# Last phase of an attention-plus-experts kernel: turned rows read back from DRAM, the residual added by GpSimd

### What is the reference?

```python
x = x + xattn(ctx_768, layernorm(x), mask, ...)      # (64, 128, 256)
n1 = layernorm(x)
x = x + mixed_experts(n1) + shared(n1)
# shared(n1) = (silu(n1 @ shared_gate.T) * (n1 @ shared_up.T)) @ shared_down.T
# mixed_experts: per row, the weighted sum of its 4 chosen experts' outputs
```

### What was edited?

All 32 units now keep their n1T in DRAM during attention. In the last phase the 24 later units load it into a ring of three buffers instead of normalising and turning again, and GpSimd does the add of `x1`, except for the last unit. The statistics `mr` are no longer kept.

```diff
-    n1T_kept = nc.dram_tensor("n1T_kept", [EARLY, P, 2 * D], fp32).ap()
+    n1T_kept = nc.dram_tensor("n1T_kept", [UNITS, P, 2 * D], fp32).ap()
-        mr = sb("mr", [P, NB, 2])
+        spare_n1T = sb("spare_n1T", [P, 2 * D])
-        esum, e2 = part(2, D), part(2, 2, D)
+        esum, e2 = part(2, 2, D), part(2, 2, D)
+        n1T_ring = [spare_n1T[:, :], late_set[0], late_set[1]]
+        def sums_by(u):
+            return (u - EARLY) * (UNITS + 1) // (UNITS - EARLY + 1)
...
 # SyncE
-                if (s + -2).exists() and s.n - 2 < EARLY:
+                if (s + -2).exists():
                     save_n1T(s + -2)
             spread_rows(Unit(UNITS // 2 - 1, 0))
+            save_n1T(Unit(UNITS // 2 - 1, 0))
             sp.wait_ge(y_done, NB)
             load_experts(below_wo, E)
...
+            save_n1T(Unit(UNITS // 2 - 1, 1))
...
+            def load_late_n1T(u):
+                ge(sp, sgu_full, 2 * (u - 2))
+                sp.dma_start(n1T_ring[(u - EARLY) % 3], n1T_kept[u]).then_inc(late_n1T_in[(u - EARLY) % 3], 16)
+            load_late_n1T(EARLY)
+            sp.wait_ge(dn_full, TILES)
+            load_late_n1T(EARLY + 1)
+            load_late_n1T(EARLY + 2)
             for n in range(SLOTS):
                 sp.wait_ge(y_out[n], 16 * ((TILES - 1 - n) // SLOTS + 1))
-            sp.wait_ge(dn_full, TILES)
...
             for v in range(ER_DEPTH):
                 load_er(v)
+            ahead = EARLY + 3
             for v in range(UNITS - 1):
+                while ahead < UNITS and sums_by(ahead - 2) <= v:
+                    load_late_n1T(ahead)
+                    ahead += 1
                 if v + ER_DEPTH < UNITS:
                     load_er(v + ER_DEPTH)
                 store(v)
...
 # GpSimd
+            def sum_all(v):
+                pool.wait_ge(dD, v + 1)
+                pool.wait_ge(sx_done, 2 * v + 2)
+                ge(pool, stored[v % 2], 16 * (v // 2))
+                pool.tensor_tensor(res[:, v % 2], esum[:, v % 2], x1[:, at(2 * v, 2), :], ALU.add).then_inc(res_done, 1)
+            for v in range(UNITS - 1):
+                sum_all(v)
...
 # TensorE
-            shared_turn(EARLY)
             for u in range(EARLY, UNITS + 1):
                 if u < UNITS:
                     shared_up(u, 0)
-                if u + 1 < UNITS:
-                    shared_turn(u + 1)
-                if u < UNITS:
                     shared_up(u, 1)
                 if u >= EARLY + 1:
                     shared_down(u - 1)
...
 # in shared_up
-                    pe.wait_ge(nt_ev, u - EARLY + 1)
+                    pe.wait_ge(late_n1T_in[(u - EARLY) % 3], 16 * ((u - EARLY) // 3 + 1))
...
 # ScalarE
-            norm_again(EARLY)
-            turned(EARLY)
             for u in range(EARLY, UNITS):
-                if u + 1 < UNITS:
-                    norm_again(u + 1)
                 shared_silu(u, 0)
-                if u + 1 < UNITS:
-                    turned(u + 1)
                 shared_silu(u, 1)
...
 # in n1_copy
-                ge(act, n1T_saved, 16 * upto(u.n, EARLY))
+                ge(act, n1T_saved, 16 * u.n)
...
 # VectorE
+                ge(dve, res_done, v - 1)
-                dve.tensor_tensor(esum, e2[:, :, 0, :], e2[:, :, 1, :], ALU.add).then_inc(dD, 1)
+                dve.tensor_tensor(esum[:, v % 2], e2[:, :, 0, :], e2[:, :, 1, :], ALU.add).then_inc(dD, 1)
-                while summed < (u - EARLY + 1) * (UNITS + 1) // (UNITS - EARLY + 1):
+                while summed < sums_by(u + 1):
                     sum_experts(summed)
-                    sum_all(summed)
                     summed += 1
```

More of the change, by code:

```diff
@@ L283, in build @@
         er_in = [sem(f"er_in{n}") for n in range(ER_DEPTH)]
-        nh, nt_full, nt_ev = sem("nh"), sem("nt_full"), sem("nt_ev")
+        late_n1T_in = [sem(f"late_n1T_in{n}") for n in range(3)]
         sgu_full, ssg_done, sh_done = sem("sgu_full"), sem("ssg_done"), sem("sh_done")
         sd_full, sx_done = sem("sd_full"), sem("sx_done")
-        dC, dD, res_done = sem("dC"), sem("dD"), sem("res_done")
+        dC, dD, res_done, last_done = sem("dC"), sem("dD"), sem("res_done"), sem("last_done")
         stored = [sem("stored0"), sem("stored1")]
@@ L352, in build @@
         up_banks = [[ps[0], ps[2]], [ps[3], ps[1]]]
-        def n1_of(u):
-            return late_set[0].rearrange("p (j n) -> p j n", j=2)
+        n1T_ring = [spare_n1T[:, :], late_set[0], late_set[1]]
+        def sums_by(u):
+            return (u - EARLY) * (UNITS + 1) // (UNITS - EARLY + 1)
         def n1T_of(u):
-            flat = early_n1T[:, u] if u < EARLY else late_set[1]
+            flat = early_n1T[:, u] if u < EARLY else n1T_ring[(u - EARLY) % 3]
             return flat.rearrange("p (k n) -> p k n", k=2)
@@ L472, in _ @@
                     load_experts(above - 1, above)
+                    sp.wait_ge(n1T_saved, 16 * UNITS)
                     sp.dma_start(w_dn[:, early:E], down[:, early:E]).then_inc(weights_l, 16)
+            def load_late_n1T(u):
[5 more added lines that the diff above has]
+            load_late_n1T(EARLY + 2)
             for n in range(SLOTS):
                 sp.wait_ge(y_out[n], 16 * ((TILES - 1 - n) // SLOTS + 1))
-            sp.wait_ge(dn_full, TILES)
             er_d = expert_out.rearrange("(b p k) n -> p b k n", p=P, k=TOPK)
@@ L495, in _ @@
                 store(v)
+            assert ahead == UNITS
             for j in range(2):
-                sp.wait_ge(res_done, UNITS + j)
+                sp.wait_ge(last_done, j + 1)
                 sp.dma_start(out_d[:, 2 * UNITS - 2 + j, :], res[:, 1, j, :]).then_inc(stored[1], 16)
@@ L888, in _ @@
             dbank = [psS[:, 0].rearrange("p a n -> p (a n)"), psS[:, 1].rearrange("p a n -> p (a n)")]
[L890 to L897, removed]
             def shared_up(u, mm):
@@ L1265, in _ @@
             in_order(step, UNITS)
[L1267 to L1279, removed]
             def shared_silu(u, mm):
@@ L1443, in norms @@
                 rsqrt(link, ra[:, lo:top], va[:, lo:top], ry[:, lo:top], rt[:, lo:top])
[L1444 to L1447, removed]
                 link(dve.scalar_tensor_tensor(nb[:, lo:hi], mv[:, lo:hi, 0], -1.0, ra[:, lo:hi], ALU.mult, ALU.mult))
@@ L1893, in sum_experts @@
                 dve.wait_ge(er_in[v % ER_DEPTH], 16 * (v // ER_DEPTH + 1))
+                ge(dve, dD, v)
                 four = er[:, v % ER_DEPTH]
@@ L1909, in sum_last @@
                     dve.wait_ge(sx_done, 2 * v + j + 1)
-                    dve.tensor_tensor(res[:, v % 2, j, :], esum[:, j, :], x1[:, 2 * v + j, :], ALU.add)\
-                       .then_inc(res_done, 1)
+                    dve.tensor_tensor(res[:, v % 2, j, :], esum[:, v % 2, j, :], x1[:, 2 * v + j, :], ALU.add)\
+                       .then_inc(last_done, 1)
             summed = 0
```

### What does the profiler show before the change?

One profiled execution on the slowest core, in us unless ns is written; L12 is line 12 of the kernel. 1 busy time (PEld: TensorE's weight loads), 2 busy tenths in 40 slices (PEclk: granted clock), 3 DMA queues, 4 the chain that ended last, 5 costly groups with the idle time before them and its releaser, 6 DMA issues.

```text
span 1341.5 us, 32944 instructions
## 1 busy us (share of the span) xinstructions
PE 1298.0 (97%) x8718; PEld 1043.2 (78%) x8718; DVE 972.0 (72%) x4498; ACT 1011.6 (75%) x2730; POOL 643.4 (48%) x724
## 2 busy tenths in 40 slices
PE   6999999999999999999979899999999999999997
PEld 4566676676676766766658799999999999988886
DVE  4578898888988988888887455555555555548887
ACT  4899999999999999999851566766776676653332
POOL 1113555555555555555455366666666666640000
PEclk8999999999999999999989899999999999999999
DMA  8234645535545445454487655555655555438896
GB/s 278 84 133 136 205 162 176 192 131 187 176 138 190 161 153 195 136 179 162 168 304 246 194 169 172 172 172 168 178 169 174 169 173 166 132 114 313 304 319 218
DMA packets 147714, 247.14 MB, mean 184 GB/s; under 512 B 24139, under 2 KB 110413, under 8 KB 146896
## 3 DMA queue, kind: packets, MB, share of 16 engines
q1 hardware_dynamic: 121472, 177.63, 41.3%
q0 software_dynamic: 26064, 67.42, 14.5%
HBM read 104.68 MB, written 119.96 MB: 167 GB/s over the span
## 4 chain that ended last, share of the span: by engine, by line
PE 63%; ACT 21%; DVE 9%; issue 5%; DMA 2%; SPq 0%; POOL 0%; ACTq 0%; DVEq 0%
PE psT L1033 10%; PE ps L1033 9%; PE psS L1043 9%; ACT arena L1168 6%; PE ps L916 6%; PE ps L1024 5%; PE ps L852 4%; ACT arena L1160 4%; PE psS L927 3%; PE psT L827 3%; PE psS L813 3%; PE psO L840 2%; ACT arena L1128 2%; ACT arena L1132 2%; ACT arena L1175 2%
## 5 line engine op out<-in xcount | busy, mean ns | idle before, releaser
L701 POOL DMA_INDIRECT expert_out<-pay,dest x287 | 282.1, 983 | 175.1 <-DVE dest L1878 157.4
L556 POOL DMA_INDIRECT lists<-pay,slot x168 | 174.3, 1037 | 187.7 <-PE psT L827 39.6
L1043 PE MATMUL psS<-arena,history 128*128 x574 | 171.8, 381 | 0.3 <-DVE history L1865 0.3
L1033 PEld LDWEIGHTS ps<-pad,hist_j 128*128 128x128 f32 x1152 | 152.1, 193 | 9.5 <-ACT pad L1315 2.1
L1033 PEld LDWEIGHTS psT<-pad 128*128 128x128 f32 x1144 | 151.0, 192 | 7.3
L1033 PE MATMUL ps<-pad,hist_j 128*128 128x128 f32 x1152 | 152.8, 276 | 1.9 <-ACT pad L1315 1.9
L1033 PE MATMUL psT<-pad 128*128 128x128 f32 x1144 | 151.6, 276 | 0.0
L1872 DVE TENSOR_SCALAR pay<-psS,dest 128x256 f32<-128x256 f32 x287 | 138.9, 484 | 1.6 <-PE psS L1043 1.5
L757 PE MATMUL ps<-arena 128*128 128x512 f32 x256 | 128.3, 624 | 2.6 <-ACT arena L1120 2.0
L556 POOL DMA_INDIRECT lists<-arena,slot x88 | 91.0, 1034 | 79.4 <-PE psT L827 20.6
L1168 ACT ACTIVATE arena<-arena,rden 128x256 f32<-128x256 f32 x256 | 109.1, 503 | 15.2 <-DVE rden L1466 15.1
(11 more groups left out here) (238 smaller groups left out, 3284.1 us busy)
## 6 DMA issues: line engine op xcount, KB each, us to landing
lists<-pad SPq DMA_DIRECT2D x72, 516.0 KB, 5.2
pay<-lists SPq DMA_DIRECT2D x287, 129.0 KB, 2.2
arena<-expert_out SPq DMA_DIRECT2D x32, 1024.0 KB, 7.1
pay<-pay SPq DMA_DIRECT2D x42, 384.0 KB, 3.6
x<-in_x SPq DMA_DIRECT2D x32, 256.0 KB, 4.7
out<-arena SPq DMA_DIRECT2D x31, 256.0 KB, 5.8
arena<-arena SPq DMA_DIRECT2D x20, 384.0 KB, 3.4
arena<-in_ctx SPq DMA_DIRECT2D x32, 192.0 KB, 4.6
```

The lines of the kernel that those rows point to most:

```text
L556: pool.indirect_dma_start(lists, bass.IndirectOffsetOnAxis(ap=slots(u)[:, j, k:k + 1], axis=0), paid(u)[:, j, k, :], None).then_inc(scat[3 ...
L701: pool.indirect_dma_start(expert_out, bass.IndirectOffsetOnAxis(ap=dest[:, t % DESTS, 1:2], axis=0), yy[n], None, bounds_check=T * TOPK - ...
L1033: m = pe.matmul(ps[2 + n % 2][:, which * P:(which + 1) * P], w_now[1 - n % 2][:, k, which * I:(which + 1) * I], xsT[:, n % 2, k * P:(k + 1 ...
L1043: pe.matmul(dbank[n % 2][:, 0:D], hh[:, n % 4, :], w_dn[:, at(e, 1), :].rearrange("p a n -> p (a n)"), start=True, stop=True)\
```

### How long did it take before?

| what | value |
|---|---|
| median of three runs | 1343.05 us |
| the profiled execution: its own time, its span | 1343.46 us, 1341.5 us |
| PE, DVE, ACT, POOL busy | 97%, 72%, 75%, 48% of the span |
| last phase, about 1194.7 us to the end | 146.8 us |
| DMA over the last four of 40 slices | 313, 304, 319, 218 GB/s |
| GpSimd's residual-sized add (L546, 128x512 fp32) | 1268 ns mean |
| ScalarE's copy of the turned rows of units 30 and 31 (L1188) | starts at 692.34 and 698.75 us |

### What happened to the run time?

Slower: a run takes 0.99% more time than it did.

The changed kernel takes 1357.37 us, the median of four runs (1350.85 to 1359.54), against 1343.94 us before: ratio 1.0099, 95% interval 1.0062 to 1.0136. It is slower by about 1%. They are called the quicker and the slower trace.

A forecast was written before the change was run, and what follows sets the result against it. The prediction took the DMA engines to bound the last phase at 5.53 us a unit: 2 us saved there, 2 at the start, 1.5 at the end, 1 given back, about 4.5 us, giving 1338.5 us, 8 times in 10 between 1330 and 1346.

The forecast's parts named there:

- what TensorE needs less: Last phase: without the turns TensorE alone would take 5.19 us a unit, not 5.62, 10.3 us less over 24 units.
- the strongest way to slower: Last phase: n1T loads queue behind expert loads and stop TensorE; 5.8 us a unit, 1347 us; slower overall had 0.20.
- The ceiling of the DMA engines: Last phase: full DMA share extrapolates to 351 or 369 GB/s, 5.45 to 5.73 us a unit; 5.53 us taken.
- What removing the turns is worth: Last phase: 24 turns gone, 10.3 us if TensorE set the pace, and another 2 us at the start.
- GpSimd's add: Last phase: GpSimd, idle there, takes VectorE's adds, 0.69 us for each of 31 sums, and should not set the pace.
- The 2 us at the start: Start of the last phase: TensorE no longer waits for the first turned rows, 2 us saved.
- The 1.5 us at the end: End of the last phase: VectorE catches up with less to do, 1.5 us saved.
- The 1 us given back between attention and experts: Between attention and experts: the copy of unit 31 must wait for the store of unit 30, 1 us lost.

The follow-up runs named there:

- the quicker and the slower trace: Two traced executions of the same changed kernel: the quickest of its four runs, 1350.85 us, and one from its repeat beside the follow-up kernels, 1358.24 us.

### Why was the prediction wrong?

The forecast was 1338.5 us, 4.5 us faster; the kernel became about 13 us slower, 1357.4 us in place of 1343.9.

**The main cause.** TensorE waits for turned rows (n1T) that are loaded too late. The change reads the rows of 24 units back from DRAM into a ring of three buffers. SyncE issues these loads in the order of its program, each behind the store of a sum. VectorE spreads 31 sums over 24 units, so every third step has two of them, and the load behind the second is late, always the one into the same buffer. In one round this buffer was free at 1238.71 us, when the up matmuls that read it ended; the next load into it went out at 1247.71 and landed at 1252.44 us, after TensorE had stood still for 1.69 us. Seven such stops took 16.9 us in a traced execution of 1350.85 us and 18.8 us in one of 1358.24 us. With each load issued one unit step earlier, and nothing else changed, the kernel took 1335.16 us in place of 1356.99, the stops fell from 18.8 to 2.9 us, and three units took 15.54 us in place of 17.2 to 21.1.

**The step that failed: the stops on the loads were put at nothing.** The forecast's sum was what TensorE needs less, held back by the DMA engines; it had no term for TensorE waiting until a load lands. Late loads stood beside it as the strongest way to slower, at 5.8 us a unit and 1347 us. That was right in kind, but it was tied to a saturated DMA, so it got the smaller chance, and it was too small. The rounds of the loop took 5.95 us a unit in the quicker of the two traced executions and 6.22 us in the slower. The case left out two things. The first load that reuses a buffer of the ring was issued behind the opening burst of expert loads and stopped TensorE for 6.1 us. And the granted clock of TensorE fell to the 1.2 GHz level (0.50 to 0.58 of full speed over the next 3.5 us) after three of the seven stops in the slower execution, and after one in the quicker. Set against the kernel with no late loads, whose last phase takes 135.2 us, the 161.0 us of the changed kernel's slower execution are 25.8 us more: 18.8 us of stops and 6.1 us of half clock make 24.9 of them.

**The ceiling of the DMA engines: the other step that failed.** The forecast divided GB/s by the busy share in two stretches, got 351 to 369 GB/s at full share, and made that the limit, 5.53 us a unit. With the loads one step earlier the core moved 402, 377 and 388 GB/s in three stretches, and in the last two TensorE stayed full. With the same loads sent to buffers that nobody reads, at the places where the change issues them, it moved 392 GB/s in a stretch where TensorE stayed full, and the kernel took 1334.26 us. Without these loads it took 1330.61 us, so the bytes cost 3.7 us, and they did not set the pace. The Trainium skill, "Perfetto Trace Analysis", section "Roofline", says that on a chip of this kind one core running alone can draw more than its 358 GB/s share of memory, up to about 435 GB/s from its 16 DMA engines. The 402 GB/s measured here agree with that. The two errors pulled opposite ways: without the ceiling the forecast's own terms come to 10.3 + 2 + 1.5 - 1 = 12.8 us faster, further from what was measured. That 1338.5 us missed by 19 us and not by 27 is luck.

**What removing the turns is worth: right.** The forecast said that TensorE alone would need 5.19 us a unit, and that this and the start would give 10.3 + 2 us. With the loads issued one step earlier a unit took 5.18 us. With the late loads left out (the later units then multiply the rows of the first three again) the kernel took 1330.61 us, 13.0 us less than before.

**GpSimd's add: rightly taken as harmless.** With the add put back on VectorE and the loads left, the kernel took 1356.91 us, the same. With the add alone moved to GpSimd in the kernel before, the last phase took 149.2 us, as before. It does hold VectorE: a sum that took 1.22 us took 2.32 us when GpSimd's 1.26 us add had begun just ahead of it. The Trainium skill, "SBUF — State Buffer", section "SBUF: two separate sides", says that the two engines share a port pair as an exclusive lock, so that a VectorE operation with two SBUF inputs waits for the whole of a GpSimd operation that reads SBUF and started first. The trace agrees: that sum ended 1.09 us after GpSimd's add, which is about the length of its own work.

**The start, the end and the boundary.** The 2 us at the start came: from the experts' last matmuls to the first up matmul the kernel before takes 3.29 us and the changed kernel 1.27. The 1.5 us at the end did not: from the start of the last two units' down matmuls to the end it is 11.9 us before and 12.0 us after. The 1 us given back between attention and experts was not seen in the changed kernel either: in both its traces ScalarE's copy of the last unit's turned rows does not wait for the store. It waited 1.16 us for it in the trace with the loads into unread buffers and 2.85 us in the one with no late loads.

### What carries over to other kernels?

A load that replaces compute has to be issued early enough to land: follow what stands ahead of it in its issuing engine's program, and add the large transfers queued before it, before asking whether the bandwidth suffices. If a ring of buffers and an uneven schedule share a period, look for one buffer that is always the late one. A rate seen at a busy share below one is what was asked for, not a ceiling: test it with a run that asks for more, as the earlier loads did here (402 GB/s where 351 to 369 had been extrapolated).

### What did the runs show of the hardware that was not expected?

With the loads issued one step earlier one core moved 402 GB/s over 35 us of mixed reads and writes, at a DMA share that reads 1.03, where 343 GB/s at 0.93, in the kernel before, had looked like the edge.

Short stops of TensorE do not all cost the same. In the changed kernel stops of 2.56 and 3.17 us were followed by the 1.2 GHz level, but one of 2.94 us in the kernel with earlier loads was followed by full speed (granted clock 1.00 in the next 3.5 us), as were the changed kernel's stops of 1.4 to 2.3 us.
